# Sixteen gate and up units of the FFN placed between the attention steps of the last head pair

### Which function is being tuned?

```python
# x: (16, 2048, 2048) float32; 16 heads of 128; INTER = 5632
def attention(h, Wq, Wk, Wv, Wo):
    q, k, v = (split_heads(h @ W) for W in (Wq, Wk, Wv))
    # blocks of 64 tokens; a block sees its neighbours with |bi - bj| <= 2
    scores = einsum('bhsd,bhtd->bhst', q, k) * 128 ** -0.5 + mask
    return merge_heads(einsum('bhst,bhtd->bhsd', softmax(scores), v)) @ Wo

def ffn(h, gate_w, up_w, down_w, gate_s, up_s, down_s):
    g = einsum('th,ih->ti', h, gate_w) * gate_s
    u = einsum('th,ih->ti', h, up_w) * up_s
    return einsum('ti,hi->th', silu(g) * u, down_w) * down_s

xn = layernorm(x)
out = x + attention(xn, ...) * silu(ffn(xn, ...))
```

### Which lines change?

Steps 240 to 255 of the attention loop now take one gate and up unit each (window 0, `ic` 0 to 7, both token chunks): the gate half stands where `qk_group` stood, the up half where `v_group` stood. ScalarE does the unit's Silu (`gate_silu`) after the step's exponentials, and VectorE its multiply (`hidden`) before it moves the step's transposes. Window 0 of the FFN then begins at `ic` 8. For this the on-chip memory is laid out anew: the FFN's input `XNW` overlays two of the five chunk buffers `XN`, and the first hidden rows overlay the others. The last projection pass (q = 15) goes through its units chunk by chunk, so that the fifth chunk buffer (slot 4, chunk 4) is free after 244 V units, and the two input loads wait for 128 and for 244 V units where both waited for 256. The attention output's load `load_aow` is issued two rows later.

```diff
@@ -40,22 +40,21 @@
 VW = (24576, 28672)
 EXP = 32768
 ATT = 33536
-ATTT = 34304
-OST = (35072, 36096)
+OST = (34304, 35328)
 LNX = (37120, 39168)
 XN = tuple(41216 + 8192 * c for c in range(5))
+ATTT = 82176
 AOW = (0, 8192)
-XTR = tuple(16384 + 1024 * k for k in range(3))
-SIL = tuple(19456 + 1024 * k for k in range(2))
-HDN0 = 21504
-XNW = (66560, 74752)
-ARENA = 82944
+SIL = (36864, 37888)
+XTR = (38912, 39936, 82176)
+XNW = (65792, 73984)
+ARENA = 83200
 def hdn(ic):
-    return HDN0 + 1024 * ((ic + 20) % NIC)
+    return 41216 + 1024 * ic if ic < 24 else 16384 + 1024 * (ic - 24)
 def band(qb):
@@ -68,6 +67,11 @@
     if qb <= 14:
         corners.append((0, 64, w - 64, w))
     return t0, w, corners
+
+
+def by_chunk(q):
+
+    return q % 8 == 0 or q == 15
 def r_qk(q, i):
@@ -208,7 +212,7 @@
             if r < 64:
                 q, i = r // 4, r % 4
-                e.wait_ge(u_a, 16 * q + (12 + i if q % 8 == 0 else 4 * i + 3) + 1)
+                e.wait_ge(u_a, 16 * q + (12 + i if by_chunk(q) else 4 * i + 3) + 1)
                 return
             w, k = (r - 64) // 152, (r - 64) % 152
             if k < 88:
@@ -264,9 +268,13 @@
                              in_=xn_h[cg], transpose=True).then_inc(xn_in[cg % 5], 16)
             def load_xnw(w):
-
-                sp.wait_ge(u_b, u_dn(w - 1, 0, 0) if w else N_QKV)
                 for tc in range(2):
+                    if w:
+
+                        sp.wait_ge(u_b, u_dn(w - 1, 0, 0))
+                    else:
+
+                        sp.wait_ge(u_b, (128, 244)[tc])
                     sp.dma_start(out=bf(XNW[tc], 8192).rearrange("p (c t) -> p c t", t=512),
                                  in_=xn_h[2 * w + tc], transpose=True).then_inc(xnw_in[tc], 16)
@@ -302,9 +310,9 @@
                     for cg in range(5, 8):
                         transpose_chunk(cg)
                 for w in range(NW):
-                    if item == ("r", r_gu(w, 1, 0)) and w == 0:
+                    if item == ("r", r_gu(w, 1, 1)) and w == 0:
                         load_xnw(0)
-                    if item == ("r", r_gu(w, 8, 0)):
+                    if item == ("r", r_gu(w, 10, 0)):
                         load_aow(w)
                     if item == ("r", r_dn(w, 3, 3)) and w < NW - 1:
                         load_xnw(w + 1)
@@ -408,25 +416,24 @@
                                        bf(ATTT + 384 * sl + 128 * c, 128), start=(c == 0), stop=(c == n - 1))
                 mm.then_inc(av_mm, 1)
-            def gate_up(w, ic, tc):
+            def gate_up(w, ic, tc, which):
                 u = u_gu(w, ic, tc)
                 f = u - N_QKV
-                for which in range(2):
-                    if tc == 0:
-                        wait_cast(te, ("r", r_gu(w, ic, which)))
-                    if which == 0:
-                        if ic == 0:
-                            te.wait_ge(xnw_in[tc], 16 * (w + 1))
-                        te.wait_ge(ev_a, u - 1)
-                    elif f >= 2:
-                        te.wait_ge(ev_u, f - 1)
-                    else:
-                        te.wait_ge(ev_v, N_QKV)
-                    wsl = ring[:, r_gu(w, ic, which) % R, :]
-                    for hc in range(16):
-                        mm = te.matmul(pu[2 * (u % 2) + which][:], wsl[:, 128 * hc:128 * (hc + 1)],
-                                       bf(XNW[tc] + 512 * hc, 512), start=(hc == 0), stop=(hc == 15))
-                    mm.then_inc((u_a, u_b)[which], 1)
+                if tc == 0:
+                    wait_cast(te, ("r", r_gu(w, ic, which)))
+                if which == 0:
+                    if ic == 0:
+                        te.wait_ge(xnw_in[tc], 16 * (w + 1))
+                    te.wait_ge(ev_a, u - 1)
+                elif f >= 2:
+                    te.wait_ge(ev_u, f - 1)
+                else:
+                    te.wait_ge(ev_v, N_QKV)
+                wsl = ring[:, r_gu(w, ic, which) % R, :]
+                for hc in range(16):
+                    mm = te.matmul(pu[2 * (u % 2) + which][:], wsl[:, 128 * hc:128 * (hc + 1)],
+                                   bf(XNW[tc] + 512 * hc, 512), start=(hc == 0), stop=(hc == 15))
+                mm.then_inc((u_a, u_b)[which], 1)
             def down(w, hb, tc):
                 u = u_dn(w, hb, tc)
@@ -462,18 +469,24 @@
                 v_group(u)
             for a in range(N_ATT):
                 scores(a)
-                if a < N_QKV - 16:
+                f = a - (N_ATT - 16)
+                if f < 0:
                     qk_group(a + 16)
+                else:
+                    gate_up(0, f // 2, f % 2, 0)
                 if a:
                     values(a - 1)
-                if a < N_QKV - 16:
+                if f < 0:
                     v_group(a + 16)
+                else:
+                    gate_up(0, f // 2, f % 2, 1)
                 transposes(a)
             values(N_ATT - 1)
             for w in range(NW):
-                for ic in range(NIC):
+                for ic in range(0 if w else 8, NIC):
                     for tc in range(2):
-                        gate_up(w, ic, tc)
+                        gate_up(w, ic, tc, 0)
+                        gate_up(w, ic, tc, 1)
                 for hb in range(16):
                     for tc in range(2):
                         down(w, hb, tc)
...
@@ -545,6 +558,18 @@
                 ve.tensor_copy(bf(OST[k], 1024).rearrange("p (s t) -> p s t", t=512)[:, :, 128 * (a % 4):128 * (a % 4 + 1)],
                                pav[:, 0:256].rearrange("p (s t) -> p s t", t=128)).then_inc(av_ev, 1)
+            def hidden(w, ic, tc):
+                u = u_gu(w, ic, tc)
+                ve.wait_ge(u_b, u + 1)
+                ve.wait_ge(ev_a, u + 1)
+                if w == 0 and ic == 24 and tc == 0:
+
+                    for i in range(2):
+                        ve.wait_ge(ao_st[i], 16 * 32)
+                ve.scalar_tensor_tensor(
+                    bf(hdn(ic) + 512 * tc, 512), pu[2 * (u % 2) + 1][:], us_sb[:, ic:ic + 1],
+                    f32(SIL[u % 2], 512), op0=ALU.mult, op1=ALU.mult).then_inc(ev_u, 1)
+
             for t in range(16):
                 ln_stats(t, 0)
                 ln_stats(t, 1)
@@ -560,17 +585,14 @@
                         ln_stats(t, a % 4)
                     elif a % 4 == 2:
                         ln_apply(t)
+                if a >= N_ATT - 16:
+                    hidden(0, (a - (N_ATT - 16)) // 2, a % 2)
                 move_t(a)
             move_av(N_ATT - 1)
             for w in range(NW):
-                for ic in range(NIC):
+                for ic in range(0 if w else 8, NIC):
                     for tc in range(2):
-                        u = u_gu(w, ic, tc)
-                        ve.wait_ge(u_b, u + 1)
-                        ve.wait_ge(ev_a, u + 1)
-                        ve.scalar_tensor_tensor(
-                            bf(hdn(ic) + 512 * tc, 512), pu[2 * (u % 2) + 1][:], us_sb[:, ic:ic + 1],
-                            f32(SIL[u % 2], 512), op0=ALU.mult, op1=ALU.mult).then_inc(ev_u, 1)
+                        hidden(w, ic, tc)
                 for hb in range(16):
                     for tc in range(2):
                         u = u_dn(w, hb, tc)
...
@@ -650,6 +683,8 @@
                 if a < N_QKV - 16:
                     move_qk(a + 16)
                     move_v(a + 16)
+                else:
+                    gate_silu(0, (a - (N_ATT - 16)) // 2, a % 2)
                 if 16 <= a < 80:
                     t = 16 + (a - 16) // 4
                     if a % 4 == 1:
...
```

More of the change, by code:

```diff
@@ L343, in qk_group @@
                 seq = q // 8
-                i, tc = (j % 4, j // 4) if q % 8 == 0 else (j // 4, j % 4)
+                i, tc = (j % 4, j // 4) if by_chunk(q) else (j // 4, j % 4)
                 cg = 4 * seq + tc
@@ L637, in ao_store, with gate_silu @@
                              in_=bf(OST[g % 2], 1024).rearrange("p (s t) -> p s t", t=512)).then_inc(ao_st[g % 2], 16)
+            def gate_silu(w, ic, tc):
+                u = u_gu(w, ic, tc)
+                f = u - N_QKV
+                ac.wait_ge(u_a, u + 1)
+                if f >= 2:
+                    ac.wait_ge(ev_u, f - 1)
+                if w and ic == 0:
+                    ac.wait_ge(o_add, 32 * w - 1 + tc)
+                ac.activation(f32(SIL[u % 2], 512), pu[2 * (u % 2)][:], AF.Silu,
+                              scale=gs_sb[:, ic:ic + 1]).then_inc(ev_a, 1)
             for t in range(16):
@@ L662, in scalar_program @@
             for w in range(NW):
-                for ic in range(NIC):
+                for ic in range(0 if w else 8, NIC):
                     for tc in range(2):
[L665 to L673, removed]
+                        gate_silu(w, ic, tc)
                 for hb in range(16):
```

### Where does the old version spend its time?

The page is one execution under the profiler, slowest core; times in us unless marked ns, Lnnn a source line. Parts: engine busy times, 40 slices in busy tenths (PEclk is TensorE's granted clock), DMA queues, the critical chain, the costliest instruction groups (busy, mean ns, idle before and its releaser), DMA issues.

```text
span 5921.8 us, 80797 instructions; the slowest of 8 cores (5902.8 to 5921.8 us)
## 1 busy us (share of the span) xinstructions
PE 5705.3 (96%) x30592; PEld 2872.7 (49%) x30592; DVE 1449.5 (24%) x3073; ACT 886.6 (15%) x2082; POOL 1305.3 (22%) x708
## 2 busy tenths in 40 slices
PE   3899999999977999999999999999999999999999
PEld 1566666666643444444444444444444444444444
DVE  4366655555552111111111111111111111111111
ACT  1233333333321010000001000000100000010000
POOL 0111111111101222222222222222222222222222
PEclk9999999999988999999999999999999999999999
DMA  9533324122123444665544466554446555444554
GB/s 243 139 128 131 136 83 125 69 67 82 61 75 119 156 153 148 174 211 199 195 157 154 148 188 212 187 192 157 155 148 205 189 197 188 156 156 148 175 201 146
DMA packets 290363, 911.30 MB, mean 154 GB/s; under 512 B 149696, under 2 KB 149696, under 8 KB 202944
## 3 DMA queue, kind: packets, MB, share of 16 engines
q1 hardware_dynamic: 257728, 839.00, 44.2%
q10 hardware_dynamic: 32256, 67.12, 3.0%
HBM read 805.39 MB, written 67.11 MB: 147 GB/s over the span
## 4 chain that ended last, share of the span: by engine, by line
PE 88%; DVE 5%; issue 3%; ACT 2%; DMA 1%; SPq 1%; DVEq 0%; ACTq 0%; POOL 0%; POOLq 0%
PE pu L427 41%; PE pu L442 21%; PE pu L354 10%; PE pu L455 7%; PE pu L366 5%; PE pt L391 2%; ACT arena L628 2%; DVE mx L514 1%; PE pav L406 1%; PE ps L380 1%; DVE nms L518 1%; DVE arena L528 1%; SPq L263 1%; DMA stage<-x 1%; DMA arena<-xn_h 0%
## 5 line engine op out<-in xcount | busy, mean ns | idle before, releaser
L427 PE MATMUL pu<-arena,ring 128*128 128x512 bf16 x11264 | 2434.5, 379 | 0.0
L338 POOL CAST ring<-stage 128x2048 bf16<-128x2048 f32 (+1 forms) x672 | 1245.8, 1854 | 4162.2 <-PE pu L427 1835.4
L427 PEld LDWEIGHTS pu<-arena,ring 128*128 128x128 bf16 x11264 | 1102.8, 98 | 1330.8 <-issue 3.5
L442 PE MATMUL pu<-arena,ring 128*128 128x512 bf16 x5632 | 1236.5, 379 | 0.0
L354 PE MATMUL pu<-arena,ring 128*128 128x512 bf16 x4096 | 931.7, 381 | 115.7 <-DMA arena<-xn_h 115.7
L442 PEld LDWEIGHTS pu<-arena,ring 128*128 128x128 bf16 x5632 | 551.1, 98 | 664.5
L571 DVE SCALAR_TENSOR_TENSOR arena<-pu,us_sb,arena 128x512 bf16<-128x512 f32 x352 | 264.3, 751 | 2164.9 <-PE pu L427 2164.9
L354 PEld LDWEIGHTS pu<-arena,ring 128*128 128x128 bf16 x4096 | 402.0, 98 | 571.7 <-issue 124.0
L672 ACT ACTIVATE arena<-pu,gs_sb 128x512 f32<-128x512 f32 x352 | 241.9, 687 | 2181.8 <-PE pu L427 2181.8
L366 PE MATMUL pu<-arena 128*128 128x256 bf16 x4096 | 489.0, 273 | 0.0
L455 PE MATMUL pu<-arena,ring 128*128 128x512 bf16 x2048 | 462.9, 379 | 0.0
(11 more groups left out here) (24 smaller groups left out, 1212.4 us busy)
## 6 DMA issues: line engine op xcount, KB each, us to landing
stage<-gu SPq DMA_DIRECT2D x352, 1024.0 KB, 4.9
stage<-dw SPq DMA_DIRECT2D x128, 1024.0 KB, 6.4
stage<-wqk SPq DMA_DIRECT2D x64, 1024.0 KB, 7.5
stage<-wo SPq DMA_DIRECT2D x64, 1024.0 KB, 7.5
stage<-dw SPq DMA_DIRECT2D x64, 768.0 KB, 6.0
stage<-x SPq DMA_DIRECT2D x32, 1024.0 KB, 8.9
stage<-wv SPq DMA_DIRECT2D x32, 1024.0 KB, 5.7
arena<-xtr SPq DMA_DIRECT2D x128, 256.0 KB, 7.9
```

The costliest lines, as they stand in the source:

```text
L338: gp.tensor_copy(ring[:, r % R, 0:cols], stage[:, slot, 0:cols]).then_inc(wcast, 1)
L427: mm = te.matmul(pu[2 * (u % 2) + which][:], wsl[:, 128 * hc:128 * (hc + 1)], bf(XNW[tc] + 512 * hc, 512), start=(hc == 0), stop=(hc == 15))
L442: mm = te.matmul(pu[2 * (u % 2)][:], ring[:, r_dn(w, hb, ic // 16) % R, 128 * (ic % 16):128 * (ic % 16 + 1)], bf(hdn(ic) + 512 * tc, 512), ...
```

### How fast was the old version?

| | |
|---|---|
| time, median of 3 (range) | 6247.71 us (5908.67 to 6484.52) |
| the profiled execution's own time | 5923.35 us |
| its span (slowest core; all cores) | 5921.8 us (5902.8 to 5921.8) |
| PE busy | 5705.3 us, 96% |
| VectorE, ScalarE, GpSimd busy | 24%, 15%, 22% |
| mean granted TensorE clock, by core | 0.989 to 0.990 |
| share of PE in the chain that ended last | 88% |

### Faster or slower?

Faster: a run takes 1.3% less time than it did.

| | before | after |
|---|---|---|
| profiled execution's own time | 5923.35 us | 5831.89 us |
| its span, slowest core (range of cores) | 5921.8 us (5902.8 to 5921.8) | 5830.1 us (5822.2 to 5830.1) |
| lowest time | 5908.67 us | 5831.89 us |
| median of 4 runs (highest) | 6079.97 us (6484.52) | 6331.07 us (6989.51) |
| ratio after to before | | 0.9867, 95% interval 0.9825 to 0.991 |

The chip gives some executions of either program a lower granted clock on one or both dies (two of the four after took 6830.25 and 6989.51 us, with cores at 0.81 to 0.90), and that is what lifts both medians; the ratio is taken without such executions, and single cores are read on a die that kept its clock. The kernel is faster by 1.3%, about 79 us.

What follows compares the result with a forecast made beforehand. A chain of engines, not TensorE, bounds the last 16 steps. Before 97 + 109 + 3 = 209 us; after 129 and some 3 us: 77 us less, so likeliest 5,840 us, range 5,800 to 6,190 us.

Steps and rivals of the forecast that it cites:

- What binds the stretch: Last 16 attention steps: an engine chain, not TensorE, sets the pace; transposes every 6.07 us, about 97 us in all.
- The filled step: An attention step with one gate and up unit: 6.84 + 1.24 = 8.1 us of TensorE, if clock stays 1.00.
- The ends: About 3 us before for the clock recovering, and some 3 us after for the last step's exposed transposes and values.
- The clock's return: After the last attention step, before the change: granted clock 0.68 over 10 us, costing about 3 us.
- The sum: Last 16 steps plus 16 units: 209 us before; after, 129 us and some 3 us; 77 us less.
- The table loads: ScalarE, Exp and Silu: two 1.28 us loads a step, one in the softmax chain, growing it to 6 to 6.5 us.
- 14 us steps: Strongest adverse case: loads and VectorE's multiply stretch the chain, clock halves; 95 us more, near 5,935 us; slower 0.03.
- Layout and early loads: FFN's start: input loads come earlier and weights wait staged; no saving or cost was given.
- The clock: Last 16 steps: 0.50 before, 1.00 assumed when filled; only about 3 us counted, for its recovery afterwards.
- The range: Whole kernel's time: 5,800 to 6,190 us, allowing for some of the 10% spread of the three times before.

### Why was the prediction right about the mechanism and wrong about the range?

**The main cause.** The kernel became 1.3% faster (ratio 0.9867, 0.9825 to 0.991) because each of the last 16 attention steps got one gate and up unit, and the step's softmax, in which TensorE had sat waiting, now runs under that unit's 6.84 us of matmuls. A step alone took 6.07 us at the half clock it ran at, and a unit alone takes 6.84 us; together they take 7.90 us. That saves 6.07 + 6.84 - 7.90 = 5.01 us a step, 80 us in 16, and between the last projection and the first down unit 81.2 us were measured. With 8 units in 8 of the steps 38.5 us were saved, and with 16 units crowded into 8 steps 36.9 us, so it is the number of covered steps that pays.

**What binds the stretch.** The forecast said that a chain through VectorE and ScalarE, not TensorE, sets the last 16 steps, at 6.07 us each. That held: TensorE's waits for VectorE there, 56.7 us ahead of the transposes and 6.7 us ahead of the values, shrank to 1.7 us together. Some 19 more of the 81.2 us are TensorE's own short groups of matmuls: outside the waits an old step held 2.1 us of them (97.1 less 63.4, over 16), a filled one holds 1.06 us.

**The filled step, forecast at 8.1 us.** It took 7.90. The attention's own TensorE time was put at 1.24 us, taken from steps filled with projections, and in those TensorE was not quite full: it was busy 49.09 of the 50 us that the figure came from, which leaves 0.12 us of waiting in each step. The attention takes 7.90 - 6.84 = 1.06 us, and the 0.18 us too much made the forecast saving 3 us too small. The last 0.06 us are not accounted for.

**The ends, forecast at 3 us each.** The last step's exposed transposes and values took 1.9 us, from 1845.57 us to the next unit's first matmul at 1847.51, of which TensorE waited 1.3. The clock's return in the first FFN units cost 1.4 us: from the first of them to the first down unit it was 609.0 us before and 607.6 us where the clock had been held at 1.00 by spare matmuls. They stand on opposite sides of the sum, so the two errors nearly cancel. The sum was 77 us, the chip gave 81, and the forecast of 5,840 us stands beside 5831.89 us.

**The table loads.** The forecast had the softmax chain grow from about 5 to between 6 and 6.5 us under 7.4 us of TensorE work, and thought 14 us steps possible if it didn't fit. The chain came out longer. From the start of the scores to the end of the normalising it took 6.79 us in one filled step (1782.73 to 1789.52). From the start of the transposes it took 7.12 us, against 5.51 us in a step without table loads and with the clock at 1.00. The difference is the 1.28 us load before the exponentials, and 0.34 us by which VectorE's product holds up the copy of the transposes; the product waits for its Silu, and that for the second load. The first load did not hide in ScalarE's idle time: ScalarE had been idle 3.37 us, and the load still came only when VectorE had the shift for the exponentials.

That it fits is in part luck, since the forecast compared a chain within a step and not the time from one product to the next. That ring through VectorE and ScalarE, with both loads in it, took 7.90 us, and the rows show nothing in it that waited for TensorE (from Silu's start to the product it is 0.80 us in a step where ScalarE was early and 0.79 us in one where it was late). So it is as long as TensorE's step. The normalising ended 0.78 us before the next transposes, of which 0.25 us pass in any case, but twice the ring lost some 0.3 us and did not win it back; then one step took 7.97 us (1806.11 to 1814.08).

The Trainium skill, in "ScalarE: Activation LUTs", section "What ACT_TABLE_LOAD costs", gives 1283 ns for the load and a drain of about 1380 ns beside it, 2.66 us a switch. The first figure agrees with the rows; the second doesn't: the load began at 1785.99 and its exponential at 1787.29, 1.30 us later. A drain of that size would have made the ring, and with it the steps, longer than the 7.90 us measured.

**Layout and early loads.** The forecast gave them nothing and named no cost. With the new layout, the chunk-by-chunk last pass and the early loads, but with the units back behind the last step, the ratio was 1.0003 (0.9988 to 1.0018).

**The clock.** The forecast counted only its return. It also slowed the steps themselves, by 0.30 us each: with spare matmuls in the old kernel's steps the clock stayed at 1.00 and 5.6 us came back on the core read throughout (6.6 by the medians of four cores). So of the 81.2 us, some 75 are the filling, and 6 the clock.

**The range.** This is the step that failed. The three times of before lay 10% apart, and the forecast said that "the range allows for some of that", up to 6,190 us. The median of all four executions after is 6331 us: two took 5832 us, and two took 6830 and 6990 us, with cores at a mean granted clock of 0.81 to 0.90. So the median stood 499 us above the lowest time. The forecast put the median itself at 5,840 us and allowed 350 us above it, from three values whose highest was 6485 us and whose median stood 325 us above the profiled execution. Later executions of the kernel before reached 6617 us. A kernel with the new layout and the old schedule reached 7033 us, and one with the old layout and spare matmuls 6960 us, so a time this high needs neither the filled steps nor the new layout. Whether the filled steps change how often the chip does it, four executions don't tell, and why it does it no run here shows. A median of so few executions lands on either side by chance, and only the ratio, 0.9867, carries the change.

### What carries over to other kernels?

Where a pipeline that hides one engine's chain behind another's work runs dry at its end, price it per step: the step alone plus the filler alone, less the two together. One filler in each step was worth 5 us here; a second one in the same step was worth nothing, so spread independent work from the next stage thinly over all the steps. Before taking room in memory for it, check the other engines with what the filler adds to them (here two table loads, a Silu and a product): not only that the chain within a step is shorter than the filled step, but that the time from one product to the next is. Here the two were equal, 7.90 us each, so by these rows anything more in that round would have lengthened the steps; no run tried it.

### What was not expected of the hardware?

With 14 spare matmuls a step the granted clock stayed at 1.00, though TensorE still waited 1.20 us before a step's transposes and was busy 7.37 us in 10; without them it stood at 0.50 with 3.48 us waits. Yet the half clock cost only 0.30 us in a step of 6.07 us, because among TensorE's slower matmuls only the transposes lengthened the chain, by 0.31 us; the scores still ended while VectorE was copying the transposes, at 1814.25 against 1814.35 us. A clock of 0.50 in a window says little about what it costs before one knows which of TensorE's instructions are in the chain.
